# The second feed-forward product of six decoder layers as three float32r products, with its inputs in parts

## The chip, the cores and the metric

One core of one Trainium2 chip. The metric is the device time of one execution, in microseconds (us). The kernel before takes 2673.37 us, median of three runs (2673.02 to 2677.49).

## The reference

Three small cross-attentions come first (the front), then six decoder layers with the same structure, over 8 batches of 112 tokens of width 256, a context of 375 rows of width 128, 16 heads of 64 and a hidden width of 1024. All is float32. One layer:

```python
tn = _ln(t, norm_g, norm_b)
t = _mha(tn, tn, skv, sq, sow, sob, tgt_mask) + t      # self attention, mask over 112 x 112
tn = _ln(t, norm_g, norm_b)
t = _mha(src, tn, ckv, cq, cow, cob, src_mask) + t     # cross attention on the 375 context rows
tn = _ln(t, pg, pb)
t = t + (jax.nn.relu(tn @ w1 + b1) @ w2 + b2)          # w1: 256 x 1024, w2: 1024 x 256
```

## The kernel before

Batches go in pairs (NB = 2, so 224 token columns), and the main loop has 24 steps, numbered from 0: `it = 4 * layer + pair`. Every engine has its own instruction list, written out by hand in program order, and waits on counted semaphores; nothing is planned by a tool, so the order of the lines is the order of the work. A bank of PSUM (`proj0`, `proj1`, `score0`, `score1`, `tr0`, `tr1`, `sum0`, `sum1`) has a `ready` count, raised by TensorE, and a `taken` count, raised by the engine that empties it; the table `MAIN` says how often a step fills each.

A step does, on TensorE: the output product of the self attention and the values of the next pair (L808, L813, L772); a transposed norm (`normed`, L966); the queries of the cross attention with `c_q`, one after the other into `sum0` and `sum1` (L772); 28 tiles of cross-attention scores and their weighted sums (L772, L1165), with the keys and queries of the next pair's self attention in between; the values (L1186) and the output product of the cross attention; another norm (L1205); the two feed-forward products (L772 with `f_1`, L792 with `f_2`). The self attention of the next pair is woven in: its 8 groups of 4 heads go in 4 duos through scores (`self_scores`, L1006), softmax, transposes (L1017) and sums (L1030).

A float32 product in parts: a value is split into a float32r rounding (the high part) and the float32r rest (the low part), and the product is high by high, high by low and low by high, each a float32r matmul. Before the change all products of the self attention, the scores and output product of the cross attention run so; the feed-forward products are plain float32, which TensorE executes as two instructions each.

The parts of the weights are made in the kernel, once, in rounds: SyncE loads half a weight matrix into `stage` (`load_raw`, L433), GpSimd casts it to the high part (L627) and subtracts to get the low part (L629), SyncE stores both to memory (`store_parts`, L437), and only when that store has landed loads the next half over `stage`. A layer has five weights in parts, two rounds each; `rounds_in(it)` says which rounds a step does. The first stands on GpSimd at the start of the step, after the bias (L690), the load of the next keys' parts (L637) and the parts of the context (L696, L699), and ahead of the step's first inverse deviation (L661, L663), on which VectorE's normalisation (L1550) and TensorE's `normed` wait. The second stands ahead of the step's cross-attention probabilities (L717), the third between the first and second group of self-attention probabilities (L670). A fourth, where there is one, stands ahead of groups 4 to 7; its store and the next reload stand on SyncE behind the loads of the context.

VectorE evicts the odd chunks of the first feed-forward product with bias and ReLU (`hidden`, L1935), ScalarE the even ones; TensorE's second product waits for each chunk's bank to be taken. `hT`, the result, lies in the memory of `tn`. `w_kf` holds the keys' parts of the next pair in the first half of a step, `f_1` and `f_2` in the second (`load_ff`). `c_q` is loaded once a layer.

```python
pool.tensor_copy(stage_parts[:, 0, :], stage[:, 1, :]).then_inc(stage_step, 1)                     # L627
pool.tensor_tensor(stage_parts[:, 1, :], stage[:, 1, :], stage_parts[:, 0, :].bitcast(f32), ALU.subtract)
```

The functions that the change touches, and what calls them:

## Time and profile before

| What | Value |
|---|---|
| Median of three runs | 2673.37 us |
| The profiled execution | 2676.41 us |
| Its span, first to last instruction | 2674.6 us |
| TensorE matmul busy, in the span | 2600.6 us (97%) |
| VectorE, ScalarE, GpSimd busy | 1707.7, 1344.4, 1254.3 us |
| Mean granted clock of TensorE | 0.994 of full speed |
| Bytes moved by DMA | 470.91 MB, a mean of 176 GB/s |

The page and the timelines come from one profiled execution; times in a timeline are microseconds from the start of the span. PE is TensorE, DVE VectorE, ACT ScalarE, POOL GpSimd, SPq the queue of SyncE, L772 line 772 of the kernel. Two numbers stand ahead of a row of a timeline, its start and its length; a bracket at its end gives how long the engine had been idle before and what it waited for. Names that share memory show under the name of the first: `qcT` is also `tn` and `hT`, `w_kf` is also `f_1` and `f_2`. Matmuls overlap, so the time of a group is read from its start to the start of the next one.

### The profile page before, as it was taken

The page shows a single profiled execution, that of the slowest core. Times are in us where ns is not written, and L with a number is a line of the kernel's source. Part 1 is how long each engine was busy: PE and PEld are TensorE (multiplying, and loading weights), DVE is VectorE, ACT ScalarE, POOL GpSimd, SP SyncE. Part 2 cuts the span into 40 slices and gives each one's busy share as a digit, 9 for nine tenths or more (in the row PEclk, how much of TensorE's full clock was granted, in tenths as well). Part 3 has the DMA queues.
Part 4 walks back from the last instruction along what each step waited for, and adds up shares of the span by engine and source line. Part 5 has one row for each costly group of instructions (what it writes and reads, how often), then busy time and mean ns, then how long its engine had stood idle before and what let it go on. Part 6 is the DMA issues. An engine that isn't in the chain of part 4 may idle for free.

```text
span 2674.6 us, 66193 instructions
## 1 busy us (share of the span) xinstructions
PE 2600.6 (97%) x25042; PEld 2297.9 (86%) x25042; DVE 1707.7 (64%) x6363; ACT 1344.4 (50%) x4357; POOL 1254.3 (47%) x1500
## 2 busy tenths in 40 slices
PE   8889999999999999999999999999999999999988
PEld 7768888888888898888888888888888988888977
DVE  3556666576576576666666765765766766666655
ACT  3335554554454455455555544644554555555543
POOL 2435555555455445455454454453554454444433
PEclk9999999999999999999999999999999999999999
DMA  6354655755645547557356546456465474453440
GB/s 210 126 164 174 229 155 190 239 164 210 219 171 193 156 164 253 159 180 233 110 198 211 181 174 226 150 187 207 172 213 165 159 231 138 149 166 119 147 144 5
DMA packets 193378, 470.91 MB, mean 176 GB/s; under 512 B 19677, under 2 KB 145190, under 8 KB 177958
## 3 DMA queue, kind: packets, MB, share of 16 engines
q1 hardware_dynamic: 182982, 319.87, 37.8%
q0 software_dynamic: 10080, 146.81, 14.9%
q8 instruction: 201, 3.29, 0.5%
q14 instruction: 115, 0.94, 0.1%
HBM read 402.80 MB, written 63.83 MB: 174 GB/s over the span
## 4 chain that ended last, share of the span: by engine, by line
PE 80%; POOL 9%; DVE 5%; issue 3%; DMA 2%; SPq 1%; ACT 0%; DVEq 0%; POOLq 0%; ACTq 0%
PE proj L772 18%; PE sum L1165 16%; PE score L772 14%; PE sum L772 6%; PE score L1006 3%; PE proj L792 3%; PE sum L808 2%; POOL stage_parts L629 2%; PE proj L808 2%; PE tr L1017 2%; POOL rstd L663 2%; PE sum L1030 2%; PE proj L1186 1%; PE tr L1186 1%; POOL ctx_parts L699 1%
## 5 line engine op out<-in xcount | busy, mean ns | idle before, releaser
L717 POOL TENSOR_TENSOR prob<-prob,rtotal 128x375 f32<-128x375 f32 x672 | 545.0, 812 | 462.8 <-DVE rtotal L1886 461.3
L1250 ACT ACTIVATE prob<-prob,negmax 128x375 f32<-128x375 f32 (+1 forms) x686 | 418.3, 610 | 302.9 <-DVE negmax L1877 272.7
L1165 PE MATMUL sum<-pT,ctx 32*128 32x224 f32 (+1 forms) x4608 | 474.8, 354 | 0.9 <-DVE qcT L1867 0.9
L1165 PE MATMUL tr<-pT,ctx 32*128 32x224 f32 (+1 forms) x4608 | 474.8, 354 | 0.0
L1165 PEld LDWEIGHTS sum<-pT,ctx 32*128 32x128 f32 (+1 forms) x4608 | 424.7, 185 | 33.0 <-issue 29.8
L1165 PEld LDWEIGHTS tr<-pT,ctx 32*128 32x128 f32 (+1 forms) x4608 | 424.6, 185 | 0.0
L1877 DVE CUSTOM_DVE_ANT_0 prob<-score,cbias 128x375 f32<-128x375 f32 x672 | 352.0, 524 | 101.7 <-PE score L772 95.6
L1895 DVE STREAM_TRANSPOSE pT<-prob 128x384 f32<-128x384 f32 x672 | 375.2, 561 | 3.0 <-POOL prob L717 3.0
L772 PE MATMUL score<-ctx_parts,qc_high 128*128 128x376 f32 x1344 | 365.2, 353 | 9.8 <-DVE negmax L1877 7.7
L670 POOL TENSOR_TENSOR prob<-prob,rtotal 112x448 f32<-112x448 f32 x192 | 178.6, 931 | 362.8 <-DVE rtotal L1718 359.5
L1347 ACT ACTIVATE prob<-prob,negmax 112x112 f32<-112x112 f32 x768 | 287.6, 377 | 88.5 <-DVE negmax L1736 87.1
L772 PEld LDWEIGHTS score<-ctx_parts,qc_high 128*128 128x128 f32 x1344 | 209.3, 190 | 69.3 <-issue 39.7
L772 PE MATMUL score<-ctx_parts,qc_low 128*128 128x376 f32 x672 | 224.6, 334 | 0.0
L1736 DVE CUSTOM_DVE_ANT_0 prob<-score,sbias 112x112 f32<-112x112 f32 x768 | 158.2, 270 | 21.0 <-PE score L1006 18.8
L772 PE MATMUL proj<-tnT,w_kf 128*128 128x224 f32 x768 | 162.0, 365 | 0.8 <-DVE tnT L1927 0.8
L772 PE MATMUL sum<-tnT,c_q 128*128 128x224 f32 x768 | 152.6, 358 | 1.1 <-ACT tnT L1329 1.1
L772 PEld LDWEIGHTS sum<-tnT,c_q 128*128 128x128 f32 x768 | 138.1, 193 | 14.5 <-issue 5.6
L772 PEld LDWEIGHTS proj<-tnT,w_kf 128*128 128x128 f32 x768 | 134.8, 191 | 17.6 <-issue 1.0
L629 POOL TENSOR_TENSOR stage_parts<-stage,stage_parts 128x1024 fp32r<-128x1024 f32 x60 | 142.4, 2373 | 4.9
L1347 ACT ACTIVATION_READ_ACCUMULATOR prob<-prob,negmax 112x1 f32 x768 | 144.5, 188 | 0.0
L1354 ACT ACTIVATE v<-proj 112x512 f32<-112x512 f32 x48 | 28.7, 598 | 216.3 <-PE proj L772 216.3
L1250 ACT ACTIVATION_READ_ACCUMULATOR prob<-prob,negmax 128x1 f32 (+1 forms) x686 | 128.1, 187 | 0.0
(329 smaller groups left out, 5302.2 us busy)
## 6 DMA issues: line engine op xcount, KB each, us to landing
w_vq_parts<-sa_v_parts POOLq DMA_DIRECT2D x24, 2048.0 KB, 8.7
w_out_parts<-ca_ow_parts SPq DMA_DIRECT2D x24, 2048.0 KB, 9.2
w_kf<-ff_w SPq DMA_DIRECT2D x48, 1024.0 KB, 8.0
w_kf_parts<-sa_k_parts POOLq DMA_DIRECT2D x23, 2048.0 KB, 9.3
w_vq_parts<-sa_q_parts POOLq DMA_DIRECT2D x23, 2048.0 KB, 9.8
w_out_parts<-sa_ow_parts SPq DMA_DIRECT2D x23, 2048.0 KB, 10.8
ctx<-ctx SPq DMA_DIRECT2D x192, 176.0 KB
stage<-sa_kv SPq DMA_DIRECT2D x24, 512.0 KB, 4.0
```

The lines of the kernel that those rows point to most:

```text
L629: pool.tensor_tensor(stage_parts[:, 1, :], stage[:, 1, :], stage_parts[:, 0, :].bitcast(f32), ALU.subtract)\
L670: pool.tensor_tensor(pr, pr, rtotal[0:S, G * g:G * g + G].unsqueeze(2).broadcast_to([S, G, S]), ALU.mult)\
L717: pool.tensor_tensor(row, row, rtotal[:, G * SG + i:G * SG + i + 1].broadcast_to([P, S2]), ALU.mult).then_inc(prob_ready, 1)
L772: ins = pe.matmul(bank[0:w.shape[1], 0:m.shape[1]], w, m, start=k == 0, stop=k == len(weights) - 1)
L792: ins = pe.matmul(bank[0:S, col:col + E], a, w, start=k == 0, stop=k == len(terms) - 1)
L808: ins = pe.matmul(bank[0:S, 0:E], oT_high[:, c, tokens], w_out_parts[:, n, c, :], start=c == 0 and n == 0, stop=False)
L1165: ins = pe.matmul(bank[:, 0:HT * R], ctx4[keys_of, m // (HALVES // NB), j, :], pT[keys_of, m % 2, :, j * R:(j + 1) * R], start=j == 0, sto ...
L1250: act.activation(o, i, ACT.Exp, bias=negmax[0:rows, col:col + 1], scale=scale, accum_out=total[0:rows, col:col + 1]).then_inc(exp_ready, 1)
L1347: ins = act.activation(row, row, ACT.Exp, bias=negmax[0:S, col:col + 1], scale=-1.0, accum_out=total[0:S, col:col + 1])
L1736: ins = dve.tensor_tensor_reduce(out=prob[0:S, k % PROBS, h * S:(h + 1) * S], in0=banks[name][0:S, h * S:(h + 1) * S], in1=sbias[:, g // G ...
L1877: dve.tensor_tensor_reduce(out=prob[:, t % PROBS, 0:S2], in0=banks[name][:, 0:S2], in1=cbias[:, t // TB, :], scale=-SCALE, scalar=3.4e38, ...
L1895: dve.transpose(pT[:, m % 2, i % HT, :], prob[:, i % PROBS, 0:S2B]).then_inc(turned, 1)
```

## The change

- The weight `ff_w2` becomes the sixth weight in parts, so a layer has 12 rounds instead of 10 and the whole 72 instead of 60. Steps 0 to 3 do four rounds each, later ones three each until all are done.
- In steps 1 to 22 (`in_parts`) the second feed-forward product runs as three float32r products (`out_rows_of_hidden`). The high part of the weight takes `f_2`'s place, the low part takes the place of `c_q`; both are loaded in every step, and so is `c_q`, on SyncE, once the second product is done.
- VectorE casts `hT` to its high part, two chunks at a time (`hidden_high`), GpSimd subtracts to get the low part (`hidden_low`). The high part lies in the memory of `pT`, the low part in that of `qc_high`.
- On VectorE the averages of the next pair's norm move ahead of the fifth chunk's eviction. On GpSimd the inverse deviations stand between the second and third subtraction, and the fourth round of weights goes behind the last probability group.
- Duos 1 and 2 of the self scores run one after the other, the second into `proj0` and `sum0` (`THIRD_BANKS`), ahead of the output product of the cross attention; duo 3 moves to the place of duo 2, and no scores interrupt the first feed-forward product. The groups' exponentials and maxima move with them.
- On SyncE, the loads of `ca_kT` and `ca_v` go ahead of the new wait, and the fourth round's store and reload behind it.

```diff
-    FIRST_ROUNDS = (FRONT_ROUNDS + 1, 10, 14, 17, 20)
-    LATER_ROUNDS = (0, 3, 6, 8, 10)
+    FIRST_ROUNDS = (FRONT_ROUNDS + 1, 11, 15, 19, 23)
+    LATER_ROUNDS = 3
...
+    def in_parts(it):
+
+        return 0 < it < LAST
...
+        c_q, f_2_low_parts = in_one_place("c_q", "f_2_low_parts", [P, EK, HDIM])
+        f_2_high, f_2_low = (a.rearrange("p k n -> p (k n)").rearrange("p (c e) -> p c e", c=FC)
+                             for a in (w_kf_parts[:, 1, :, :], f_2_low_parts[:, :, :]))
...
+        hT_high = pT_parts[:, 1, :, :].rearrange("p t k -> p (t k)")[:, 0:FC * T2].rearrange("p (c t) -> p c t", c=FC)
+        hT_low = qc_high[:, :, :].rearrange("p b r -> p (b r)")[:, 0:FC * T2].rearrange("p (c t) -> p c t", c=FC)
...
-            def load_ff(l):
+            def load_ff(it):
+                l = it // PAIRS
                 sp.dma_start(f_1[:, :, :], chunks(dec["ff_w1"], l)).then_inc(loaded["f_1"], 16)
-                sp.dma_start(f_2[:, :, :], chunks(dec["ff_w2"], l)).then_inc(loaded["f_2"], 16)
+                if not in_parts(it):
+                    sp.dma_start(f_2[:, :, :], chunks(dec["ff_w2"], l)).then_inc(loaded["f_2"], 16)
+                    return
+                sp.wait_ge(parts_stored, stores_until(l, "ff_w2"))
+                sp.dma_start(w_kf_parts[:, 1, :, :].bitcast(f32), stored_parts[l, "ff_w2"][:, 0, :, :]).then_inc(loaded["f_2"], 16)
+                sp.dma_start(f_2_low_parts[:, :, :].bitcast(f32), stored_parts[l, "ff_w2"][:, 1, :, :])\
+                    .then_inc(loaded["f_2_low"], 16)
...
+                if new_layer:
+                    load_ca(l + 1)
+                if in_parts(it):
+                    sp.wait_ge(ready["proj1"], at.at("proj1", FF_OUT + 1))
+                    load_c_q((it + 1) // PAIRS)
                 for r in rounds[3:4]:
                     store_parts(r)
                     load_raw(r + 1)
                 if new_layer:
-                    load_ca(l + 1)
-                    load_c_q(l + 1)
...
+                    def hidden_low(n):
+
+                        if in_parts(it):
+                            pool.wait_ge(hidden_high_ready, HALF * (it - 1) + n + 1)
+                            pool.tensor_tensor(hT_low[:, 2 * n:2 * n + 2, :], hT[:, 2 * n:2 * n + 2, :],
+                                               hT_high[:, 2 * n:2 * n + 2, :].bitcast(f32), ALU.subtract)\
+                                .then_inc(hidden_low_ready, 1)
+
+                    for g in range(4, 6):
+                        normalise_group(at, g)
+                    hidden_low(0)
+                    hidden_low(1)
+                    for i in range(NB):
+                        inverse_deviation(at)
+                    hidden_low(2)
+                    hidden_low(3)
+                    for g in range(6, SG):
+                        normalise_group(at, g)
                     for r in rounds[3:4]:
                         parts_of_weights(r)
-                    for g in range(4, 7):
-                        normalise_group(at, g)
-                    for i in range(NB):
-                        inverse_deviation(at)
-                    normalise_group(at, 7)
...
+            def out_rows_of_hidden(at, slots, between):
+
+                pe.wait_ge(loaded["f_2_low"], 16 * it)
+                for b in range(NB):
+                    tokens = slice(b * S, (b + 1) * S)
+                    if b == 1:
+                        between()
+                    bank = fill(at, slots[b])
+                    for c in range(FC):
+                        if b == 0 and c % 2 == 0:
+                            pe.wait_ge(hidden_high_ready, HALF * (it - 1) + c // 2 + 1)
+                        for n, w in enumerate((f_2_high, f_2_low)):
+                            pe.matmul(bank[0:S, 0:E], hT_high[:, c, tokens], w[:, c, :], start=c == 0 and n == 0, stop=False)
+                    for c in range(FC):
+                        if b == 0 and c % 2 == 0:
+                            pe.wait_ge(hidden_low_ready, HALF * (it - 1) + c // 2 + 1)
+                        ins = pe.matmul(bank[0:S, 0:E], hT_low[:, c, tokens], f_2_high[:, c, :], start=False, stop=c == FC - 1)
...
+                        self_scores(at, 2, THIRD_BANKS)
...
-                            self_scores(at, 2)
+                            self_scores(at, 3)
...
-                    chunked(at, f_1, tnT, range(FC // 2))
-                    if not final:
-                        self_scores(at, 3)
-                    chunked(at, f_1, tnT, range(FC // 2, FC))
+                    chunked(at, f_1, tnT, range(FC))
...
+                        if c == 0 and not final:
+                            self_exponentials(at, 6, range(0, 2))
...
+                        if c == 0:
+                            self_exponentials(at, 6, range(2, G))
+                            attended_high(at, 1)
+                        elif c == 2:
+                            self_exponentials(at, 7, range(0, 2))
+                        elif c == 4:
+                            self_exponentials(at, 7, range(2, G))
+                            attended_high(at, 0)
...
+                    def hidden_high(n):
+
+                        if in_parts(it):
+                            dve.wait_ge(taken["proj0"], at.emptied("proj0", MAIN["proj0"] - HALF + n))
+                            dve.wait_ge(taken["proj1"], at.emptied("proj1", at.n["proj1"]))
+                            dve.tensor_copy(hT_high[:, 2 * n:2 * n + 2, :], hT[:, 2 * n:2 * n + 2, :])\
+                                .then_inc(hidden_high_ready, 1)
+
+                    self_reciprocals(at, 4)
+                    self_reciprocals(at, 5)
                     hidden(1)
+                    attended_low(at, 1)
+                    hidden_high(0)
+                    hidden(3)
+                    self_reciprocals(at, 6)
+                    hidden_high(1)
+                    both_averages(at, next_tokens)
+                    hidden(5)
+                    self_reciprocals(at, 7)
+                    hidden_high(2)
+                    hidden(7)
+                    hidden_high(3)
                     attended_low(at, 0)
-                    self_reciprocals(at, 4)
-                    hidden(3)
-                    attended_low(at, 1)
-                    self_reciprocals(at, 5)
-                    self_maxima(at, 6)
-                    hidden(5)
-                    self_maxima(at, 7)
-                    hidden(7)
-                    self_reciprocals(at, 6)
-                    both_averages(at, next_tokens)
-                    self_reciprocals(at, 7)
                     normed(at, next_tokens, tn_next)
```

## Rows read from the trace of the kernel before

**Rows 1.** The page's chain of waits, shares of the span by engine.

```profile
PE 80%; POOL 9%; DVE 5%; issue 3%; DMA 2%; SPq 1%; ACT 0%; DVEq 0%; POOLq 0%; ACTq 0%
```

**Rows 2.** Timeline of TensorE, step 8: start us, us, what, idle before it.

```profile
1108.12 3.35 PE L772 MATMUL proj<-tnT,w_kf 128*128 128x224 f32 x16
...
1115.56 3.62 PE L792 MATMUL sum<-w_kf,qcT 128*112 128x256 f32 x16
...
1119.02 0.93 PE L1017 MATMUL tr<-ident,prob 112*112 112x112 f32 x8
...
1121.65 3.62 PE L792 MATMUL proj<-w_kf,qcT 128*112 128x256 f32 x16
...
1125.20 1.75 PE L1030 MATMUL sum<-pT,v 112*64 112x112 f32 x32
...
1131.19 2.05 PE L808 MATMUL sum<-w_out_parts,oT_high 128*112 128x256 f32 x16
...
1134.03 1.08 PE L772 MATMUL proj<-w_vq_parts,tnT_next_high 128*112 128x512 f32 x4
...
1137.87 0.41 PE L966 MATMUL sum<-ident,qcT 112*128 112x112 f32 x2 [0.71 <-DVE qcT L1550]
```

**Rows 3.** Timeline of VectorE in the same step.

```profile
1109.94 0.45 DVE L1935 TENSOR_SCALAR qcT<-proj,f_b 128x224 f32<-128x224 f32 x1 [1.12 <-PE proj L772]
...
1116.31 0.72 DVE L1561 BATCH_NORM_STATS2 stats<-t_all 112x6 f32<-112x256 f32 x2
...
1118.37 0.41 DVE L1550 TENSOR_SCALAR qcT<-t_all,mv,rstd 112x256 f32<-112x256 f32 x1 [0.49 <-POOL rstd L663]
...
1119.30 0.94 DVE L1550 TENSOR_SCALAR qcT<-t_all,mv,rstd 112x256 f32<-112x256 f32 x1 [0.52 <-POOL rstd L663]
```

**Rows 4.** Groups by line of VectorE: count, busy us, mean ns, idle before.

```profile
L1696 DVE CAST tnT_next_high<-pT 128x224 fp32r<-128x224 f32 x48 | 12.1, 294 | 0.0
```

**Rows 5.** Timeline of GpSimd, end of step 8, start of 9.

```profile
1117.44 0.19 POOL L661 TENSOR_TENSOR veps<-mv,eps 112x1 f32<-112x1 f32 x1
...
1119.16 0.93 POOL L670 TENSOR_TENSOR prob<-prob,rtotal 112x448 f32<-112x448 f32 x1
...
1125.88 1.28 POOL L690 TENSOR_TENSOR tw<-t_all,o_bias 112x512 f32<-112x512 f32 x1 [5.79 <-DVE t_all L1823]
...
1127.10 0.62 POOL L637 DMA_DIRECT2D w_kf_parts<-sa_k_parts  x1
...
1131.55 2.40 POOL L629 TENSOR_TENSOR stage_parts<-stage,stage_parts 128x1024 fp32r<-128x1024 f32 x1
```

**Rows 6.** Timeline of SyncE's queue, start of step 2.

```profile
392.73 1.39 SPq L437 DMA_DIRECT2D sa_q_parts<-stage_parts  x1
...
399.95 0.35 SPq L433 DMA_DIRECT2D stage<-sa_kv  x1
```

**Rows 7.** Timeline of GpSimd, start of step 2.

```profile
404.21 1.04 POOL L627 CAST stage_parts<-stage 128x1024 fp32r<-128x1024 f32 x1 [0.77 <-DMA stage<-sa_kv]
```

**Rows 8.** Timeline of TensorE, start of step 2.

```profile
411.63 0.41 PE L966 MATMUL sum<-ident,qcT 112*128 112x112 f32 x2 [1.53 <-DVE qcT L1550]
```

**Rows 9.** Timeline of SyncE's queue, step 8.

```profile
1035.69 0.35 SPq L433 DMA_DIRECT2D stage<-sa_kv  x1
```

**Rows 10.** Timeline of GpSimd, step 8.

```profile
1035.07 0.60 POOL L637 DMA_DIRECT2D w_vq_parts<-sa_q_parts  x1 [0.80 <-PE proj L772]
...
1046.18 1.03 POOL L627 CAST stage_parts<-stage 128x1024 fp32r<-128x1024 f32 x1 [10.51 <-DMA stage<-sa_kv]
```

**Rows 11.** Timeline of TensorE, step 8, scores of the cross-attention.

```profile
1051.58 0.61 PE L772 MATMUL score<-ctx_parts,qc_high 128*128 128x376 f32 x2 [1.30 <-DVE negmax L1877]
```

**Rows 12.** DMA issues: count, KB each, median us from issue to landing.

```profile
w_kf_parts<-sa_k_parts POOLq DMA_DIRECT2D x23, 2048.0 KB, 9.3
...
stage<-sa_kv SPq DMA_DIRECT2D x24, 512.0 KB, 4.0
```

**Rows 13.** Stretch of step 23: length, busy us by engine, clock, DMA, GB/s.

```profile
2584.80:2591.60 6.80, 5.65 (x16) 4.91 (x17) 0.39 (x1) 1.68 (x4) 1.17 (x1) 0.51 0.97 404
```

More of the change, by code:

```diff
@@ L426, in load_raw @@
                     sp.wait_ge(parts_stored, 16 * r)
-                if which in ("sa_ow", "ca_ow"):
+                if which in ("sa_ow", "ca_ow", "ff_w2"):
                     half = HC // EK
@@ L997, in _, with self_scores @@
             OUT_SLOTS = ("sum1", "proj1")
-            def self_scores(at, duo):
+            def self_scores(at, duo, names=SCORE_BANKS):
                 b, c = heads_of(duo)
-                pe.wait_ge(negmax_ready, at.at("negmax", at.self_0 + 2 * duo))
+                if names == SCORE_BANKS:
+                    pe.wait_ge(negmax_ready, at.at("negmax", at.self_0 + 2 * duo))
+                else:
+                    for name in names:
+                        fill(at, name)
                 for n in range(G):
@@ L1107, in _ @@
                         values(at, (3,))
-                    weights("c_q")
+                    pe.wait_ge(loaded["c_q"], 16 * max(it, 1))
                     emptied(at, "sum0")
@@ L1223, in between @@
                                 normed(at, 2, "proj0", tn_next)
-                    out_rows(at, [hT[:, c, :] for c in range(FC)], [f_2[:, c, :] for c in range(FC)], written=1,
-                             slots=OUT_SLOTS, between=None if final else between)
+                    if in_parts(it):
+                        out_rows_of_hidden(at, OUT_SLOTS, between)
+                    else:
+                        out_rows(at, [hT[:, c, :] for c in range(FC)], [f_2[:, c, :] for c in range(FC)], written=1,
+                                 slots=OUT_SLOTS, between=None if final else between)
                     if not final:
@@ L1476, in _ @@
                     if not final:
+                        for name in THIRD_BANKS:
+                            at.next(name)
                         self_exponentials(at, 2)
                         self_exponentials(at, 3)
+                        self_exponentials(at, 4)
+                        self_exponentials(at, 5)
                         self_probabilities(at, 0)
```

73 lines of the change are left out of this document (39 added, 34 removed).

## The prediction

> **What bounds the kernel now.** I read the chain of waits first: TensorE holds 80% of it, GpSimd 9% [rows 1]. So time goes only where TensorE has fewer passes, or waits, and the wait to look for is one on GpSimd. Next the timeline of TensorE over one step (step 8), because 24 nearly equal steps make up the span: the feed-forward part from 1108.12, the two batches of the second product at 1115.56 and 1121.65, the end of the step's products at 1125.20, and the only idle time worth a name, 0.71 us at 1137.87, a norm of the next step [rows 2]. Then GpSimd's timeline across that border, which names the cause of that wait: the bias, the parts load, the context parts, and then a round of weight parts (cast and subtraction, to 1133.95) stand ahead of the norm's inverse deviation in its queue [rows 5]. Last, SyncE's queue, which feeds those rounds [rows 6, 9]. The sum below is made against the profiled execution (2676.4 us, 3.0 above the median 2673.4), and carried over to the median as a difference.
>
> **The second product.** It runs as three float32r products in 22 of 24 steps. Before, a batch takes 1119.02 − 1115.56 = 3.46 us and 1125.20 − 1121.65 = 3.55. The attention's output product already is such a triple with the same shapes and count (24 matmuls per batch): 1134.03 − 1131.19 = 2.84 [rows 2]. So 0.65 a batch, 1.3 a step, if nothing else moves. The runs of self scores are moved, not removed: one leaves the first product, one comes earlier, and TensorE's sum of them stays. From the start of the first product (call it T) to the end of the second, before takes 17.1 us less about 1.0 for the run of scores in it: 16.1 to beat.
>
> Now the inputs in parts. Four copies on VectorE (hT_high) and four subtractions on GpSimd (hT_low) are new, and the second averages now stand ahead of the fifth chunk's eviction on VectorE. Prices: the copy of twice 128x224 some 0.4 us, from 0.294 for one [rows 4]; the subtraction of 448 columns 1.1, an estimate between 1.28 for 512 and 2.40 for 1024 [rows 5]; averages, to the start of the deviations that wait for them, 1117.44 − 1116.31 = 1.13 [rows 3, 5]; both inverse deviations 1119.16 − 1117.44 = 1.7 [rows 5].
>
> Whether copies and subtractions run beside each other decides. VectorE's normalisation from SBUF takes 0.41 at 1118.37, but the next one, begun at 1119.30 while GpSimd multiplies from 1119.16 to 1120.09, ends at 1120.24 [rows 3, 5]: it sat until GpSimd was done. I take the copies to behave so. The Trainium skill (SBUF — State Buffer, "SBUF: two separate sides") says that VectorE in a two-port mode and GpSimd hold a shared port pair for a whole instruction, the other one blocked; the two rows agree, and by that rule the sum is the one that follows, without it the first rival.
>
> In us after T: the first odd chunk is evicted from 1.8 [rows 3]; the attended subtraction waits for ScalarE, and the first copy is done at about 3.7 (an estimate; 2.8 without that wait). GpSimd: first subtraction to 4.9, the second copy is held till then and ends at 5.1, second subtraction to 6.3, with the averages beside it to 6.25. Only then comes the eviction of the fifth chunk, to 6.65, so the last chunk, due at 5.75, starts at 6.7 and the first product ends at 7.5. Deviations with a copy in between to 8.2, last copy 8.45, third and fourth subtractions to 9.6 and 10.8. TensorE: 16 passes with the high parts from 7.5 to 9.4, low parts to 10.1, waits for the fourth, ends the batch at 11.2. The stretch between the batches was 1121.65 − 1119.02 = 2.6 [rows 2]; it can shrink to 2.0, as the averages are done earlier, but the sixth and seventh probability groups (0.93 each) queue behind the fourth subtraction, to 12.8. Second batch from 13.2 to 16.0. So the 1.3 us are nearly all given back: 0.2 a step is my value, bounds −0.4 (every handover later) and +1.8 (no blocking: 1.3 + 0.6, less 0.1). Over 22 steps: **−4 us**, bounds +9 and −40.
>
> **The weight rounds and their queue.** A sixth weight per layer makes 72 rounds of 60. Steps 0 to 3 now have four each (before: 3, 4, 3, 3), later ones three. The fourth round's store stands on SyncE, and in steps 1 to 3 it now stands behind a wait for the end of the second product (E, 1125.2 in step 8) and behind the new load of c_q, whose place the low part of ff_w2 held till then. Queued behind it: the reload of stage, which waits until the store has landed. Who waits for that reload: GpSimd's first round of the next step, then the norm, then TensorE.
>
> GpSimd comes to that round at 1131.55 less its cast, 1130.4, or E + 5.2 [rows 5]. When does the reload land? After E, c_q (1.05 MB) and the store (1.05 MB) go out on SyncE's queue, and from E + 1.9 the next keys' parts (2.1 MB) on GpSimd's [rows 5]. At 404 GB/s, the rate of a stretch with DMA at 0.97 [rows 13], 4.2 MB take 10.4 us; from E + 1.4 and with 0.7 for the end (estimates) the store has landed at E + 12.5. The reload takes 4.0 [rows 12]: E + 16.5, so 11.3 us late. Bounds: if the parts load took no share, 5.2 us for 2.1 MB, E + 11.3, 6 late; if the store lands only after the whole parts load (E + 1.9 + 9.3 [rows 12], then 2.6 and 0.5), 13 late. That a SyncE load can sit behind a parts load is seen at 1035.69: a 512 KB reload, issued 0.6 us after the queries' parts load at 1035.07, had GpSimd wait 10.51 us, to 1046.18 [rows 9, 10]. The Trainium skill (DMA: Bandwidth & Descriptors, "Queues, rings and completion order") has each engine alternate between queues by packet, and so speaks for sharing; by it the landing at E + 12.5 stands, and the bound without a share for the parts load falls away.
>
> That lateness reaches TensorE one for one: in step 2 of the kernel before, the one border with a fourth round ahead of it (store at 392.73, reload at 399.95 [rows 6]), GpSimd waited 0.77 us [rows 7] and TensorE's norm wait was 1.53 instead of 0.71 [rows 8, 2]. Three borders (into steps 2, 3, 4): **+34 us**, bounds 18 and 39; the 0.8 of before goes. Step 0 has no such wait on SyncE, its store goes out about when its round is done: 0, bounds 0 and 3.
>
> Idle TensorE can also lose clock: the granted clock is 0.51 over 6.8 us of step 23, where it had only 16 matmuls to do [rows 13]; that is the lower of its two levels, 1.2 GHz. Half speed over 6.8 us costs 3.4; three times 0 to 3.4, I take **+4** in all.
>
> **The rest.** The third round in eight more steps (3.5 us of GpSimd) lies between two probability groups of which the second is needed some 6 us later; cover gone, 3.5 each. Step 20 gets a first round where it had none, which is what the norm's 0.71 wait is made of: **+1**, bounds 0 and 3.5. Loads of c_q in every step: first in SyncE's queue after E, 1.05 MB in 2.6 us at the above rate, wanted after the norm at E + 12.6 [rows 2]: 0, and if late, c_q is what TensorE waits for. ff_w2's second half: a megabyte more in mid-step, wanted some 50 us later: 0. The second run of scores goes into proj0 and sum0, whose evictions stand before it: 0.
> The second round: where a step's first store is slow, its second reload gets behind the queries' parts load, as at 1035.69; TensorE then idled 1.30 us [rows 11]. c_q makes that likelier in steps 5 to 19, and takes the cause out of steps 8 and 16 (c_q is no longer loaded with ca_kv there): 0, bounds −3 and 15 × 1.3 = +20.
>
> Sum: −4 + 34 − 1 + 4 + 1 = +34, 2676.4 to about 2710 in a profiled execution, **2707** at the median.
>
> **Rivals.**
> (1) Copies and subtractions don't hold each other up. For it: each engine has idle time there. Against: the 0.94 row. Then TensorE keeps 1.8 a step, −40, the clock holds: 2673 − 40 + 34 − 1 + 1 = **2667**. This ends on the other side, and decides from (34 + 5)/22 = 1.8 us a step on.
> (2) The fourth round's reload is in time, the wait not doing what I read: 2673 − 4 = **2669**. Against: both orders are written in the queue.
> (3) The second reload falls behind the queries' parts in all steps 5 to 19: 2707 + 20 = **2727**. For: the case of step 8 [rows 9 to 11]; against: in step 2 the first store, at its worst, cost 0.8 only [rows 7, 8].
> (4) The subtractions come later still, 0.4 lost a step: 2707 + 13 = **2720**.
>
> **How the numbers follow.** Chances: forecast 0.62 (its own range 2684 to 2722), rival 1 0.13, rival 2 0.07, rival 3 0.09, rival 4 0.09. A measurement of this kernel tells 0.2%, 5 us, from no change. Faster: half of rival 1 and most of 2, 0.13. Same: the rest of them and a sliver of the forecast, 0.09. Slower: 0.78. Range 2669 to 2726: from the two rivals on the fast side to rival 3.
>
> **What would show it.** In the trace of after: GpSimd's L627 at the start of steps 2, 3 and 4 waiting some 11 us for a stage load, and TensorE's L966 idle as long there; the clock row below 1 right behind. In steps 5 to 19: the second product's batches at 2.8 to 2.9 us apart from their waits, the last chunk of the first product about 1 us late, a wait for GpSimd's low parts at the end of the first batch. The forecast is wrong if the waits at those three borders are under 3 us, or if a regular step, from E to E, is more than 1 us shorter than before.

## The result, and the profile after

The kernel after takes **2728.08 us** (median of four runs, 2727.49 to 2730.23) against 2675.43 for the kernel before beside it: a ratio of 1.020 (95% interval 1.0185 to 1.0214), 53 us slower. The forecast was 2707, with a range up to 2726: the direction came as forecast, the size was missed (34 us forecast, 53 measured).

The page of after, its span, busy times, clock and DMA share, the chain, and the group of the weight rounds' cast (its columns: busy time, mean ns | idle time before, and what ended it):

```profile
span 2726.5 us, 67339 instructions
PE 2588.1 (95%) x25394; PEld 2308.8 (85%) x25394; DVE 1778.9 (65%) x6451; ACT 1341.0 (49%) x4357; POOL 1391.3 (51%) x1612
...
PEclk9999998988999999999999999999999999999999
...
PE 74%; POOL 8%; DVE 7%; DMA 6%; issue 3%; ACT 2%; DVEq 0%; SPq 0%; POOLq 0%; ACTq 0%
...
L649 POOL CAST stage_parts<-stage 128x1024 fp32r<-128x1024 f32 x72 | 74.8, 1039 | 171.1 <-DMA stage<-sa_kv 53.5
```

TensorE is busy 12.5 us less than before (2588.1 against 2600.6), and yet the kernel is 53 us longer: it waits. In the chain its share fell from 80% [rows 1] to 74%, and that of DMA rose from 2% to 6%. The clock dips in slices 7, 9 and 10, where the borders into steps 2 to 4 lie.

Which border costs what was read from starts of TensorE's rows: from the end of one step's second product (E) to the next step's first matmul with `c_q`. Before, a regular border takes 14.3 us (the one into step 2, behind the fourth round, 15.1). After, each measured against the same border before, the one into step 1 takes 7.7 us more, into step 2 13.8, step 3 14.8, step 4 14.2: 50.5 in all. In the borders into steps 5 to 19 the difference is 0.0. Here is the border into step 2 (E = 408.82), first SyncE's queue, then GpSimd's, then TensorE (start, length, and in brackets the idle time before and what ended it):

```profile
408.92 0.40 SPq L464 DMA_DIRECT2D c_q<-ca_q  x1
409.36 0.53 SPq L449 DMA_DIRECT2D sa_q_parts<-stage_parts  x1
423.75 0.35 SPq L445 DMA_DIRECT2D stage<-sa_q  x1
```

```profile
410.72 0.62 POOL L659 DMA_DIRECT2D w_kf_parts<-sa_k_parts  x1
...
427.36 1.04 POOL L649 CAST stage_parts<-stage 128x1024 fp32r<-128x1024 f32 x1 [13.24 <-DMA stage<-sa_q]
```

```profile
408.82 1.75 PE L1089 MATMUL sum<-pT,v 112*64 112x112 f32 x32
...
432.27 0.61 PE L1021 MATMUL sum<-ident,qcT 112*128 112x112 f32 x2 [11.70 <-DVE qcT L1613]
434.74 0.63 PE L1021 MATMUL sum<-ident,qcT 112*128 112x112 f32 x2 [1.85 <-DVE qcT L1613]
...
437.73 2.50 PE L808 MATMUL sum<-tnT,c_q 128*128 128x224 f32 x7
```

The fourth round's store is issued at E + 0.5 and has landed when SyncE goes on, at 423.75: 14.4 us for 1 MB (the same store, 6.1 us in step 0). The reload behind it takes 3.6, GpSimd's first round of the step starts 13.24 us late, and TensorE's norm waits for it. What held the store is seen in the transfers of 417 to 421, while the next keys' parts load was under way (queue q0 is GpSimd's, q1 SyncE's):

```profile
DMA packets 161, 1.65 MB, mean 413 GB/s; under 512 B 1, under 2 KB 1, under 8 KB 80
...
q0 software_dynamic: 80, 1.31, 78.8%
q1 hardware_dynamic: 80, 0.32, 21.5%
```

Both queues move 80 packets. But a packet of the parts load is 16 KB (1.31 MB / 80) and one of the store 4 KB, so GpSimd's queue gets four fifths of the bytes, and what is left of the store ends with the parts load (E + 14.9 and E + 15.5).

A regular step, from E to E, takes 103.24 us against 103.56 (medians of steps 5 to 19): 0.32 less. In step 8, TensorE from the first product on (T = 1165.17), then VectorE's four copies of the high part, then the GpSimd subtractions that run beside the second and the fourth:

```profile
1165.17 5.83 PE L808 MATMUL proj<-tnT,w_kf 128*128 128x224 f32 x28
1171.71 1.02 PE L808 MATMUL proj<-tnT,w_kf 128*128 128x224 f32 x4 [0.71 <-DVE qcT L2009]
1172.41 0.44 PE L865 MATMUL sum<-w_kf_parts,pT_parts 128*112 128x256 f32 x1
...
1174.47 0.37 PE L865 MATMUL sum<-w_kf_parts,pT_parts 128*112 128x256 f32 x1 [0.33 <-DVE pT_parts L2023]
...
1178.10 0.35 PE L865 MATMUL proj<-w_kf_parts,pT_parts 128*112 128x256 f32 x1
...
1181.10 1.75 PE L1089 MATMUL sum<-pT,v 112*64 112x112 f32 x32
```

```profile
1168.42 0.38 DVE L2023 CAST pT_parts<-qcT 128x448 fp32r<-128x448 f32 x1
...
1169.27 0.99 DVE L2023 CAST pT_parts<-qcT 128x448 fp32r<-128x448 f32 x1
...
1171.76 0.40 DVE L2023 CAST pT_parts<-qcT 128x448 fp32r<-128x448 f32 x1
...
1173.32 1.09 DVE L2023 CAST pT_parts<-qcT 128x448 fp32r<-128x448 f32 x1
```

```profile
1168.88 1.13 POOL L764 TENSOR_TENSOR qc_high<-qcT,pT_parts 128x448 fp32r<-128x448 f32 x1 [1.02 <-DVE pT_parts L2023]
...
1173.00 1.16 POOL L764 TENSOR_TENSOR qc_high<-qcT,pT_parts 128x448 fp32r<-128x448 f32 x1
```

From T to E are 15.93 us, where before 17.08 stood [rows 2] with a run of scores in it. The second and fourth copy sit until GpSimd's subtraction is over, the two others take 0.4.

So by the trace: four borders 50.5, the slow clock that runs on behind them 4.0, the border into step 20 0.9, less some 6 over nineteen steps of 0.32; with 2.5 more in the front, ahead of step 0's queries, that is 51.9, the difference of the two profiled spans (2726.5 and 2674.6). Smaller gains and losses, of up to 1.9 us, cancel. The 2.5 lie inside the scatter: the kernels of this document share the front, and in their traces those queries start anywhere from 203.9 to 208.5.

### The profile page after: what moved, and what is told of

It is laid out like the page before. It is cut to its first block, busy times and chain, and to the rows that moved or that the text cites. A ratio compares the mean times of both kernels' runs of the same rounds, so it can differ in the third digit from the quotient of the medians.

```text
span 2726.5 us, 67339 instructions
## 1 busy us (share of the span) xinstructions
PE 2588.1 (95%) x25394; PEld 2308.8 (85%) x25394; DVE 1778.9 (65%) x6451; ACT 1341.0 (49%) x4357; POOL 1391.3 (51%) x1612
## 3 DMA queue, kind: packets, MB, share of 16 engines
q0 software_dynamic: 10080, 146.81, 14.3%
## 4 chain that ended last, share of the span: by engine, by line
PE 74%; POOL 8%; DVE 7%; DMA 6%; issue 3%; ACT 2%; DVEq 0%; SPq 0%; POOLq 0%; ACTq 0%
PE sum L1224 16%; PE proj L808 14%; PE score L808 13%; PE sum L808 5%; PE tr L1076 3%; PE score L1065 2%; POOL stage_parts L651 2%; DVE pT_parts L2023 2%; PE sum L844 2%; PE proj L844 2%; PE sum L1089 2%; PE proj L865 2%; PE proj L1245 1%; PE tr L1245 1%; DMA ff_w_parts<-stage_parts 1%
## 5 line engine op out<-in xcount | busy, mean ns | idle before, releaser
L651 POOL TENSOR_TENSOR stage_parts<-stage,stage_parts 128x1024 fp32r<-128x1024 f32 x72 | 170.7, 2371 | 5.9
L649 POOL CAST stage_parts<-stage 128x1024 fp32r<-128x1024 f32 x72 | 74.8, 1039 | 171.1 <-DMA stage<-sa_kv 53.5
L808 PEld LDWEIGHTS sum<-tnT,c_q 128*128 128x128 f32 x768 | 141.4, 196 | 14.8 <-issue 4.7
L1613 DVE TENSOR_SCALAR qcT<-tw,mv,rstd 112x256 f32<-112x256 f32 x96 | 51.8, 539 | 145.2 <-POOL rstd L685 145.2
L1301 ACT ACTIVATE pT<-tr 112x448 f32<-112x448 f32 (+1 forms) x104 | 55.7, 536 | 165.8 <-PE tr L1076 160.3
```

The source lines that it names most:

```text
L808: ins = pe.matmul(bank[0:w.shape[1], 0:m.shape[1]], w, m, start=k == 0, stop=k == len(weights) - 1)
```

## The experiments

E is again the end of a step's second product, T the start of its first.

**1. SyncE's order alone.** Steps 1 to 3.

```diff
+                for r in rounds[3:4]:
+                    store_parts(r)
+                    load_raw(r + 1)
                 if in_parts(it):
                     sp.wait_ge(ready["proj1"], at.at("proj1", FF_OUT + 1))
                     load_c_q((it + 1) // PAIRS)
-                for r in rounds[3:4]:
-                    store_parts(r)
-                    load_raw(r + 1)
```

> Edit: on SyncE the fourth round's store and reload stand ahead of the wait for the end of the second product and of the load of c_q, in steps 1 to 3; GpSimd's order stays as in the kernel after. Theory A (the transfers of SyncE's queue that are still under way when the packets of the next keys' parts load begin get only a small share and end with that load): the store, issued about E - 1 instead of E + 0.5 and with no c_q ahead of it, lands at about E + 5; the reload behind it falls under the parts load, as at the border into step 1, which this edit doesn't touch, and lands at E + 12 to E + 13. So GpSimd's cast at the start of steps 2, 3 and 4 waits about 7 us instead of 13.2, and the kernel takes about 2708 (three times 6.5). Theory B (the wait on SyncE and c_q ahead of the store are the whole lateness): the waits at those three borders fall under 1 us, about 2684. Theory C (the SyncE order doesn't matter): 2728.

Measured 2709.84 (ratio 1.0123, 1.0106 to 1.0140). At the border into step 2 (E = 406.96), SyncE's reload and GpSimd's rows:

```profile
410.34 0.35 SPq L445 DMA_DIRECT2D stage<-sa_q  x1
```

```profile
408.87 0.62 POOL L659 DMA_DIRECT2D w_kf_parts<-sa_k_parts  x1
...
419.66 1.04 POOL L649 CAST stage_parts<-stage 128x1024 fp32r<-128x1024 f32 x1 [7.40 <-DMA stage<-sa_q]
```

Theory A, to 2 us: the store now lands in 4.3 us, but the 512 KB reload, issued 1.5 us behind the parts load, takes 9.3. The wait on SyncE and `c_q` are a little under half of the lateness (13.24 to 7.40); the rest is the parts load.

**2. SyncE's order and GpSimd's.** As 1, with GpSimd's fourth round ahead of groups 4 to 7.

```diff
+                    for r in rounds[3:4]:
+                        parts_of_weights(r)
                     for g in range(4, 6):
                         normalise_group(at, g)
...
-                    for r in rounds[3:4]:
-                        parts_of_weights(r)
```

> Edit: the SyncE order as in the first run, and GpSimd does the fourth round ahead of the probability groups 4 to 7, as in the kernel before, so that it is done some 13 us earlier. Theory A: the store goes out behind the context loads at about E - 6, the reload lands at about E + 4, before the parts load's packets begin, in time for GpSimd at E + 5.2: the waits at the borders into steps 1, 2, 3 and 4 all fall under 1 us, which gives back 7.7 + 13.8 + 14.8 + 14.2 us and about 4 of slow clock behind them; the round itself delays groups 4 and 5 and the first subtraction by about 1 us in four steps: about 2678. Theory B expects the three borders back and the border into step 1 unchanged: about 2686. If the moved rounds cost their full 3.4 us in each step: about 2688.

Measured 2695.80 (1.0077, 1.0053 to 1.0101), 18 us above what theory A was made to give. The borders into steps 2 and 3 were in time as it says (the reload issued 0.2 and 0.7 us ahead of the parts load), but those into steps 1 and 4 lost 7.8 and 9.5. A border into step 1 as late as before the edit is what theory B expects too, so this run alone does not decide between the two; experiment 3 does. The step of my expectation that failed is that moving GpSimd's round makes the store early: SyncE itself was late. The context loads hold it, and in step 3 the loads of `c_kT` and `c_v`, until E − 4.6 and E − 2.5, against E − 5.9 in step 1. The round's own place costs 0.9 us ahead of the second product in steps 1 to 3, as much as its old place cost between the batches there.

**3. The parts load out of the way.** The kernel after, in steps 1 to 4 the next keys' parts load behind GpSimd's first weight round.

```diff
-                    if it < LAST:
+                    if it < LAST and not 0 < it < 5:
                         load_parts(it + 1, "sa_k", "w_k")
...
                     for r in rounds[0:1]:
                         parts_of_weights(r)
+                    if 0 < it < 5:
+                        load_parts(it + 1, "sa_k", "w_k")
```

> Edit: the kernel after, but in steps 1 to 4 GpSimd issues the load of the next keys' parts behind its first weight round instead of ahead of it; SyncE's order and the fourth round stay as they are, behind the wait and c_q. Theory A: with the parts load away the store lands at about E + 7 and the reload at E + 11, so GpSimd waits about 6 us instead of 13.2 at the borders into steps 2 to 4 and under 1 us at the border into step 1 (6.3 in the kernel after): 7.7 + 3 x 8 back, about 2696; the keys' parts then land some 10 us later, and are wanted at E + 26 at the earliest. Theory B (only the wait on SyncE and c_q count): the three waits stay at 12 to 13 us and the kernel at about 2728.

Measured 2714.64 (1.0138, 1.0117 to 1.0159). SyncE's wait and `c_q` stay, yet at the border into step 2 the store lands at E + 8.8 instead of E + 14.9, and GpSimd waits 7.84 instead of 13.24; into step 1 it waits 2.24 instead of 6.31. Theory B falls. The time is 18 above theory A's: the store was 2 us slower than its estimate, in step 3 `c_kT`, `c_v` and `c_q` share the queue with it, and the moved load meets the queries' parts and the second round, which then waits 10.98 us in step 1. The load now delays another round.

**4. Two copies on ScalarE.** The kernel after; the second and fourth copy of the high part on ScalarE, with a semaphore of their own.

```diff
                         elif c == 4:
+                            hidden_high(1)
                             self_exponentials(at, 7, range(2, G))
                             attended_high(at, 0)
                     if final:
                         break
+                    hidden_high(3)
```

> Edit: the kernel after, with the second and fourth copy of hT's high part (128x448) done by ScalarE instead of VectorE. In the kernel after these two took 0.99 and 1.09 us on VectorE in step 8 where GpSimd's subtraction ran beside them, and 0.38 and 0.40 where it didn't. Theory (VectorE's copy sits until GpSimd's subtraction is over, and that makes the fifth chunk's eviction and the last subtraction late): TensorE's wait for the last chunk (0.71 us in step 8) and for the fourth high part (0.33) go, 1.0 us a step in 22 steps, about 2706. Rival 1 of the prediction in reverse (copies and subtractions don't hold each other up, the lateness is only the order of the evictions): under 0.2 us a step, 2724 to 2728. If ScalarE's later exponentials make the sixth and seventh probability group late: above 2728.

Measured 2723.92 (1.0176, 1.0158 to 1.0194). The last chunk's wait went, 0.92 us from T to the second product, as the theory says; 0.67 of it came back inside the first batch (4.29 us instead of 3.62), where TensorE now waits for GpSimd:

```profile
1177.90 0.49 PE L875 MATMUL sum<-w_kf_parts,qc_high 128*112 128x256 f32 x2 [0.60 <-POOL qc_high L767]
```

A regular step is 0.2 us shorter than after's. The time is the rival's (2724), but not for its reason: the copies' wait was real, and behind it another one, for GpSimd's subtractions, ended last.

**5. One subtraction fewer on GpSimd.** As 4, with the last subtraction on VectorE and VectorE's first copy earlier (not shown below).

```diff
+                            dve.tensor_tensor(hT_low[:, 6:8, :], hT[:, 6:8, :], hT_high[:, 6:8, :].bitcast(f32), ALU.subtract)\
+                                .then_inc(hidden_low_ready_2, 1)
...
                     hidden_low(2)
-                    hidden_low(3)
```

> Edit: the kernel after, with the work on hT spread: ScalarE does the second and fourth copy, VectorE the last subtraction instead of GpSimd, and VectorE's first copy goes ahead of its attended subtraction. In the fourth run, where only the two copies moved, the last chunk of the first product came 0.7 us earlier and the stretch from the first to the second batch grew by 0.67, as TensorE then waited for GpSimd's third and fourth subtraction behind the inverse deviations. Theory (GpSimd's chain of four subtractions of 1.13 us and 1.7 us of deviations ends last): with one subtraction less and the first begun some 0.5 us earlier, the stretch between the batches falls from 6.4 to about 5.0 us, a step is 1.6 us shorter than in the kernel after, about 2692. Rival (the stretch between the batches is set by the norm and the probability groups, not by the subtractions): it stays above 6.2, about 2722.

Measured 2727.49 (1.0195, 1.0180 to 1.0211): my theory fell. The stretch from the start of the first batch to that of the second, 5.7 us in after and 6.4 in experiment 4, grew to 6.7. VectorE's subtraction, then the GpSimd subtraction beside it:

```profile
1170.88 1.93 DVE L2047 TENSOR_TENSOR qc_high<-qcT,pT_parts 128x448 fp32r<-128x448 f32 x1 [0.17 <-ACT pT_parts L1307]
```

```profile
1171.18 1.15 POOL L767 TENSOR_TENSOR qc_high<-qcT,pT_parts 128x448 fp32r<-128x448 f32 x1
```

It took 1.93 us and ended 0.5 after GpSimd's, and VectorE's norm behind it came late in turn (TensorE waits 0.43 for it). So the rival's end came true by a way that it did not name: the stretch follows both engines, and VectorE sits behind GpSimd with a subtraction too. The Trainium skill (SBUF — State Buffer, "SBUF: two separate sides") counts VectorE instructions with two SBUF inputs among those that shut out, or are shut out by, a GpSimd instruction that reads SBUF; the row agrees.

**6. No parts in layer 0, the old schedule.** `ff_w2` is split from layer 1 on, the first four steps do three, four, three and three rounds, and GpSimd's fourth round is placed as in 2.

```diff
-    IN_PARTS = [(l, name) for l in range(L) for name in PARTS]
-    FIRST_ROUNDS = (FRONT_ROUNDS + 1, 11, 15, 19, 23)
+    IN_PARTS = [(l, name) for l in range(L) for name in PARTS if l > 0 or name != "ff_w2"]
+    FIRST_ROUNDS = (FRONT_ROUNDS + 1, 10, 14, 17, 20)
     LATER_ROUNDS = 3
+    IN_PARTS_FROM = PAIRS
...
-        return 0 < it < LAST
+        return IN_PARTS_FROM <= it < LAST
```

> Edit: the kernel after, with ff_w2 of layer 0 not split: the second product runs in parts in steps 4 to 22 only, and the weight rounds go by the schedule of the kernel before in steps 0 to 3 (three, four, three, three; the one fourth round's store ahead of everything that waits for the second product, and GpSimd's round ahead of the probability groups). Theory A (the whole loss is the fourth rounds' lateness, the product itself gains 0.3 to 0.4 us a step): 19 times -0.35, +1 for a first round in step 20: about 2670, no border above 1.5 us of wait. Rival (something else of the change costs too, such as the load of c_q in every step or the moved scores): 2676 or more.

Measured 2675.91 (1.0001, 0.9993 to 1.0010): the loss is gone, but 6 us of the forecast gain are missing. The trace has 6.8 at one border, that into step 2, behind the one fourth round that is left:

```profile
399.28 0.35 SPq L446 DMA_DIRECT2D stage<-sa_kv  x1
```

```profile
398.23 0.62 POOL L662 DMA_DIRECT2D w_kf_parts<-sa_k_parts  x1
407.93 1.04 POOL L652 CAST stage_parts<-stage 128x1024 fp32r<-128x1024 f32 x1 [6.29 <-DMA stage<-sa_kv]
```

Before, the same reload was issued at 399.95 [rows 6], 0.10 us ahead of the parts load at 400.05, and GpSimd waited 0.77 [rows 7]. Here it is issued 1.05 us behind it and GpSimd waits 6.29. So about one microsecond of issue time goes with 5.5 of wait; experiment 11 moves it back.

**7. Experiments 5 and 6 together.** No edit of its own.

> Edit: the fifth and the sixth run together: ff_w2 in parts from layer 1 on, the schedule of rounds of the kernel before in the first four steps, and the work on hT spread over ScalarE, VectorE and GpSimd. Theory: the two gains add: 2670 less 19 times 1.6 is about 2640, faster than both kernels. Rival (the stretch between the batches does not shrink): about 2665.

Measured 2676.37 (1.0005, 0.9996 to 1.0013): no better than 6. With 5 fallen its theory falls too. It is 11 us above its rival's 2665 as well; 7.1 of them are at the border into step 2, as in 6.

**8. The plain product, all else as after.** Without copies and subtractions; `f_2` is loaded whole.

```diff
-                sp.dma_start(w_kf_parts[:, 1, :, :].bitcast(f32), stored_parts[l, "ff_w2"][:, 0, :, :]).then_inc(loaded["f_2"], 16)
+                sp.dma_start(f_2[:, :, :], chunks(dec["ff_w2"], l)).then_inc(loaded["f_2"], 16)
...
                     if in_parts(it):
-                        out_rows_of_hidden(at, OUT_SLOTS, between)
-                    else:
+                        pe.wait_ge(loaded["f_2_low"], 16 * it)
+                    if True:
                         out_rows(at, ...
```

> Edit: the kernel after with only the second product undone: it runs as plain float32 from the whole ff_w2, without copies and subtractions of hT; the rounds, the order of the queues, the loads (c_q and ff_w2's low part in every step) and the moved scores stay. Theory A (the product in parts gains only 0.3 to 0.4 us a step and the loss is all in the rounds): 22 times that above the kernel after, about 2736, with the same waits at the borders into steps 1 to 4. Rival 1 of the prediction (the product gains 1.8 a step and something else hides it): about 2768. Rival 4 (the product loses 0.4 a step): about 2719.

Measured 2715.19 (1.0146, 1.0133 to 1.0160): faster than after, on the side of rival 4. TensorE in step 8:

```profile
1160.41 6.49 PE L808 MATMUL proj<-tnT,w_kf 128*128 128x224 f32 x32
1166.74 3.62 PE L828 MATMUL sum<-w_kf,qcT 128*112 128x256 f32 x16
...
1172.34 3.62 PE L828 MATMUL proj<-w_kf,qcT 128*112 128x256 f32 x16
1175.89 0.32 PE L1089 MATMUL sum<-pT,v 112*64 112x112 f32 x2
```

From T to E 15.48, against 15.93 with parts: the product in parts **loses** 0.45 a step (by whole steps 0.42: a regular one takes 102.82 us here, 103.24 in after). The 0.32 that after gains over before came from the moved scores and the order of evictions, 0.74 a step, which the forecast had at nothing. No run tells these two apart.

**9. Store and reload ahead of the context loads.** As 2, with SyncE's fourth round earlier still.

```diff
                 load_out_parts((it + 1) // PAIRS, "sa_ow", "w_o")
+                for r in rounds[3:4]:
+                    store_parts(r)
+                    load_raw(r + 1)
                 load_pair_ctx4(next_p)
```

> Edit: the kernel after, with GpSimd's fourth round ahead of the probability groups as in the second run, and its store and the next reload on SyncE ahead of the loads of the context (they take some 10 us of that queue), so that the reload is issued at about E - 6 at all four borders. Theory A (what decides is whether the reload is issued before the next keys' parts load, at E + 1.9): TensorE's wait at the borders into steps 1 to 4 falls to that of a regular step; the second run still had 7.7 and 9.5 us at the borders into steps 1 and 4, whose reloads were issued at E + 2.75 and E + 5.4, so about 2696 less 17, 2679. Rival (a fourth round in a step costs its place whatever the order, through the context loads that come later): no better than the second run's 2696.

Measured 2687.59 (1.0041, 1.0027 to 1.0055). All four reloads land by E − 3, GpSimd's first round waits at none of the four borders, and those into steps 1, 2 and 3 lose 0.0, 0.3 and 1.0 (TensorE waits 0.98 and 0.86 for `c_q` in the last two). The 8 us above the forecast are at the border into step 4, and not from the round: SyncE issues `c_kT`, `c_v` and then `c_q` behind the delayed context loads; `c_q` leaves at E + 10.8, lands at E + 21.8, and TensorE waits for it:

```profile
635.72 4.85 PE L808 MATMUL sum<-tnT,c_q 128*128 128x224 f32 x12 [6.97 <-DMA c_q<-ca_q]
```

**10. Only the moved scores.** The product, its weights, their schedule and `c_q` as before; the self scores and the order of evictions as after; the one fourth round placed as in 9.

```diff
-    PARTS = ("sa_v", "sa_q", "sa_k", "ca_ow", "sa_ow", "ff_w2")
+    PARTS = ("sa_v", "sa_q", "sa_k", "ca_ow", "sa_ow")
...
-        return 0 < it < LAST
+        return False
```

> Edit: the second product and the weights as in the kernel before (plain product, five weights in parts, 60 rounds by the old schedule, c_q once a layer); of the change only the moved self scores stay (one run in the spare banks, none in the first product), with the order of evictions and averages that goes with them, and the one fourth round's store goes ahead of the context loads. Theory (in the run with the plain product a step from 5 on was 0.8 us shorter than before: the moved scores gain this, and the product in parts gave half of it back): 22 times -0.8, about 2657, faster than both kernels. Rival (that gain needs the loads or the rounds of the change): 2670 or more.

Measured **2658.97** (0.9934, 0.9920 to 0.9947): faster than both kernels, and 2 us from the expected 2657.

**11. Experiment 6 with the store early.** Its edit is that of 9.

> Edit: the sixth run (ff_w2 in parts from layer 1 on, old schedule of rounds in steps 0 to 3) with the one fourth round's store and reload ahead of the context loads. In the sixth run the reload was issued at E + 2.9, 1.05 us behind the next keys' parts load, and TensorE lost 6.8 us at the border into step 2; in the kernel before it was issued 0.1 us ahead of that load and the loss was 0.8. Theory A: those 6.8 us go, 2676 less 7 is about 2669. Rival (that border's wait is not the reload's place): 2676.

Measured 2668.79 (0.9970, 0.9961 to 0.9980), as theory A gives it: the border into step 2 lost 6.8 us in 6 and nothing here. It is 10 us slower than experiment 10, near what its parts should cost by experiment 8: 0.45 in 19 steps, and 0.9 at the border into step 20.

**12. The split's work left out.** The low part is not made; the evictions write the rounded high part, and the product reads it in place of the low part too.

```diff
-                        chunk(at, hT[:, c, :], T2, ACT.Relu, bias=f_b1[:, c:c + 1])
+                        chunk(at, (hT_high if in_parts(it) else hT)[:, c, :], T2, ACT.Relu, bias=f_b1[:, c:c + 1])
...
-                        ins = pe.matmul(bank[0:S, 0:E], hT_low[:, c, tokens], f_2_high[:, c, :], ...
+                        ins = pe.matmul(bank[0:S, 0:E], hT_high[:, c, tokens], f_2_high[:, c, :], ...
```

> Edit: the kernel after without the work of splitting hT: the evictions write the rounded high part at once, and the product reads it in place of the low part too, so copies, subtractions and the waits on them are gone, and the low part of hT with them; TensorE's matmuls are the same in number and shape. Theory (the split's copies and subtractions, on the way from the first product to the second, eat the 0.65 us a batch that the float32r product saves): the stretch from the first product to the second is as in the run with the plain product (6.3 us), the batches 0.6 us shorter than there, 1.6 us a step less than the kernel after, about 2692. Rival 4 (the product itself is not faster in this place, whatever the split): 2715 or more.

Measured 2692.50 (1.0057, 1.0043 to 1.0071), as the theory gives it. TensorE in step 8:

```profile
1150.17 6.49 PE L808 MATMUL proj<-tnT,w_kf 128*128 128x224 f32 x32
1156.33 0.44 PE L867 MATMUL sum<-w_kf_parts,pT_parts 128*112 128x256 f32 x1
...
1159.32 0.93 PE L1076 MATMUL tr<-ident,prob 112*112 112x112 f32 x8
...
1161.40 0.35 PE L867 MATMUL proj<-w_kf_parts,pT_parts 128*112 128x256 f32 x1
...
1164.40 1.27 PE L1089 MATMUL sum<-pT,v 112*64 112x112 f32 x22
```

A batch takes 1159.32 − 1156.33 = 2.99, and from its end to the second batch pass 2.08. From T to E there are 14.23 us, 1.7 less than in after, where the matmuls are the same: that is what making the parts costs.

## Why the prediction was right or wrong

**The bound, and the direction: right.** Time was lost in waits on GpSimd's weight rounds at the borders of the first layer, as forecast, and none in the regular ones.

**The fourth round's lateness: the step that failed.** The term was 34 us, three borders at 11.3. By TensorE it was 13.8, 14.8 and 14.2, and by GpSimd's own wait 13.24 into step 2. The store landed at E + 14.9, forecast for E + 12.5. I let two queues share the rate by bytes from E + 1.9 on, and named the other case, the store only after the whole parts load, as a bound ("13 late"). The time came out like that bound, but not in its way. From 411 to 415 all bytes were SyncE's:

```profile
q1 hardware_dynamic: 334, 1.30, 92.8%
```

The first packet of the parts load shows at 415.5 (E + 6.7), 4.8 us after its issue, when `c_q` had landed and about half of the store had gone; why it began so late is open. From then on the rest of the store got a small share. The Trainium skill (DMA: Bandwidth & Descriptors, "Queues, rings and completion order") has an engine alternate by packet, and the 80 packets of each queue from 417 to 421 agree. What failed is what I took from it: equal turns are equal bytes only where the packets are of one size. By the rows, 16 KB against 4 KB, SyncE gets a fifth. [rows 9, 10] had shown it already: 512 KB held for 10.51 us.

**The border into step 1: the second failure.** The term stood at 0 with bounds 0 and 3, since step 0's store has no wait ahead of it on SyncE. The border lost 7.65. SyncE's and GpSimd's rows of that border (E = 295.86):

```profile
292.29 0.53 SPq L449 DMA_DIRECT2D ff_w_parts<-stage_parts  x1
298.41 0.40 SPq L441 DMA_DIRECT2D stage<-ff_w  x1
```

```profile
297.74 0.62 POOL L659 DMA_DIRECT2D w_kf_parts<-sa_k_parts  x1
...
307.45 1.04 POOL L649 CAST stage_parts<-stage 128x1024 fp32r<-128x1024 f32 x1 [6.31 <-DMA stage<-ff_w]
```

The store does go out early, but the reload behind it leaves 0.67 us after the parts load was issued, and takes 9 us. I asked whether the store waits, and not on which side of the parts load its reload falls. Experiments 1, 6, 9 and 11 show that this side decides, at every border. The wait on SyncE was one way to the wrong side; GpSimd's later round and the slow issue of the context loads are others. Of the 19 us by which the forecast fell short, 17.5 lie at these four borders: 50.5, with the slow clock inside them, against 34 − 1.

**The clock: right in kind, too small in size.** Three times 0 to 3.4 were allowed, and +4 taken; four stretches fell to half, and cost some 9. At the border into step 2 TensorE had no matmul for 11.7 us, up to 432.27. The granted clock fell within that time and stayed at its lower level, 1.2 GHz, after it; from 424 to 440 (columns: stretch and length, busy time of each engine, clock, DMA share, GB/s):

```profile
424.00:440.00 16.00, 5.87 (x17) 4.66 (x18) 4.38 (x8) 1.32 (x3) 7.78 (x10) 0.51 0.46 151
```

From the second norm to `c_q` it took 437.73 − 434.74 = 2.99 us, where 1139.52 − 1137.87 = 1.65 stood before: 1.3 a border inside those 50.5, and 4.0 in all behind them (the 32 matmuls with `c_q` took 7.0 to 7.4 us instead of 6.2).

**The second product: the number came near, for the wrong reason.** 0.2 us a step was taken, 0.32 measured, and the course of it, in us after T: last chunk at 6.7 (measured 6.54), second product at 7.5 (7.24), second batch at 13.2 (12.93), E at 16.0 (15.93). The wait for low parts did not come; one of 0.33 for the fourth high part did. Rival 1 falls by the copies, 0.99 and 1.09 beside a subtraction and 0.4 without. But I booked the sum to the product. Experiment 8 parts it: the moved scores and the new order of evictions gain 0.74, the product in parts loses 0.45 (rival 4's sign and size, but against the plain product in the new order), in a place where its own matmuls would have gained 1.25 (experiment 12 against 8). And a batch costs 2.99 here, not the 2.84 of the attention's output product.

**The rest.** Step 20: +1 forecast, 0.9 measured. `c_q` in every step: nothing in regular borders, as forecast. Rival 3 falls, though the measured 2728 lies beside its 2727: the second rounds of steps 5 to 19 lose at most 0.4, and in steps 8 and 16 TensorE gains 0.4 and 1.4 where `c_q` is no longer loaded with `ca_kv`, inside the bound of 3.

## What to carry to other kernels

A small load that the critical path waits for belongs ahead of a large one of another queue, in issue time, and the margin is worth looking up: here one microsecond decided over 5.5 us of wait. When two queues share, as at 417 to 421, count packets and multiply each by its size; the view of the DMA queues has both. And where a change carries several edits, undo the one it is named for first: the gain here was in the moved scores and the order of evictions that came with them, and the faster matmuls were paid for with splitting work on two engines that shut each other out.

## What was not expected of the hardware

- **Issuing is not free on SyncE.** A step's twelve context loads take 10 to 17 us of its queue: in step 1 the fourth round's store left at E − 14.1 ahead of them (experiment 9) and at E − 5.9 behind them (experiment 2). What stands behind them is late without any wait written there.
- **VectorE's start in the trace is not its turn.** In experiment 5 its subtraction begins at 1170.88 and GpSimd's at 1171.18; GpSimd's ran its usual 1.15 us to 1172.33, VectorE's ended at 1172.81. In steps 1 to 3 it took 2.82 us instead of 1.93 and ended as far behind the next GpSimd instruction, a probability group: it was passed over twice.
